# Three chained group-norm convolutions: the order of VectorE's work at a layer's beginning, with ScalarE's and TensorE's order to match

## The chip, the core and the metric

The program runs on one core of a Trainium2 chip. The metric is the device time of one execution in microseconds (us). Before the change it is 1002.47 us, the median of three runs that lie between 1001.99 and 1002.96.

## What is computed

The input is x with batch 4, 512 tokens and 512 channels (16 heads of 32). Four residual layers follow each other, each on a group norm of the stream:

```python
x = x + _L0_conv_ref(_gn(x), gate_w, w1, w2, w3)      # a top-2 mixture of 8 experts
x = x + _L1_conv_ref(_gn(x), w3, w7, w15, w_mix)      # convolutions of 3, 7 and 15 taps over the tokens
x = x + _L2_conv_ref(_gn(x), w3, w7, w15, w_mix)
x = x + _L3_conv_ref(_gn(x), w3, w7, w15, w_mix)

def _gn(v, G=32, eps=1e-05):                          # v: batch, 512 tokens in 32 groups, 16, 32
    g = v.reshape(B_, G, C_ // G, H_, W_)
    m = jnp.mean(g, axis=(2, 3, 4), keepdims=True)
    s = jnp.var(g, axis=(2, 3, 4), keepdims=True)
    return ((g - m) / jnp.sqrt(s + eps)).reshape(v.shape)
```

A convolution layer filters each channel with three causal filters and mixes the 96 results of a head down to 32 channels. The mean and variance of the norm go over 16 tokens and all 512 channels, so the next layer's norm of a batch needs the sums of all heads of that batch.

## The kernel before

`experts_part` computes the mixture until about 655 us of the span. `conv_part` computes the three convolution layers, `l` = 0, 1, 2, after it. Filters and mixing matrix have been multiplied together beforehand, and a head is a chain of matmuls that accumulate in one of five PSUM banks.

**Tasks.** A layer is 22 tasks in the order of `LAYER_ORDER`, one head each (`head(n)`, L1761 to L1806). Heads 11, 12 and 6 come first, and for them the four batches are halved into two pairs: task 0 is head 11 on pair 0, task 1 head 12 on pair 0, task 2 head 6 on pair 0, and tasks 3, 4 and 5 are the same heads on pair 1. Ten heads on all four batches follow (task 6 is head 13), then heads 3, 4 and 5 on pair 0 and again on pair 1. The last three, called TAIL + 3 to TAIL + 5 in the code, are the second pair's last tasks. A task of heads 11 or 12 has three units of 12 matmuls each, every unit on one piece, then 3 matmuls on `shared` and 2 on `single`: 41 in all, 256 columns wide where the task is on one pair. A task of head 6 has 23. Between units, PE may have other work (`between`, L1808).

**Pieces.** A piece is a group of 32 channels, normed and split into a rounded part and the rest. `PIECES` says in which order they are made: 0 to 5 are groups 1 to 6 of pair 0, 6 to 11 the same groups of pair 1, and from 12 on come groups 11, 12, 7, 8, 9 and so on for all batches. Task 0 reads pieces 0, 1, 2, task 1 reads 3, 4, 5, task 2 reads 1, 2, 3, tasks 3 to 5 the same of pair 1, and task 6 reads pieces 14, 15, 16. For a piece, VectorE (DVE) makes the normed values in two instructions (`norm`, L1568 and L1570) into one of two `scaled` buffers, ScalarE (ACT) makes the rounded copy (`high`, L1460), and VectorE subtracts to get the rest (`low`, L1578). `norm(i)` waits until `low(i - 2)` has freed its buffer. GpSimd (POOL) casts parts of finished pieces into `shared` (L1416) and `single` (L1427, L1430).

**Sums and statistics.** VectorE adds a finished task's PSUM bank to the stream (`add`, L1587) and so frees the bank. ACT squares the stream (`square`, L1467), and VectorE reduces the stream and the squares (`reduce`, L1595 and L1600) into one of two `partial` buffers. PE adds such a partial sum up over partitions (`total`, L1758), in seven parts, of which 5 and 6 are the second pair's last two; it does it where its hand-written order says, in `between`. When the last total is there, `stats_begin` (L1609 to L1615, four small instructions on VectorE), `root` (L1471, ACT) and `stats_end` (L1621, VectorE) give mean and deviation for the pair. `norm` of pieces 6 on needs the statistics of pair 1.

Every engine works through its instructions in the order in which they are written. So the order at the beginning of a layer is what the code writes out by hand: on VectorE in the loop that begins at L1662, from L1683 on, on ACT at L1504 to L1512, and on PE by the calls of `total` in `between`, at L1827 and L1828.

Of the kernel before, what the change touches and what calls it, by code (L numbers as in the profile page):

```python
# [103 lines left out]
TAIL = LAYER_TASKS - 6  # L104
EARLY = 6
TASKS = [(l, h, pair) for l in range(LAYERS) for h, pair in LAYER_ORDER]
PIECES = [(j, pair) for pair in range(2) for j in range(1, 7)] + [(j, None) for j in (11, 12, 7, 8, 9, 10, 13, 14, 15, 0)]
# [1119 lines left out]
def conv_part(nc, block, lasting_ctx, acc, out, filters, lasting):  # L1227
# [9 lines left out]
    with ExitStack() as ctx:  # L1237
# [205 lines left out]
        @block.scalar  # L1443
        def _(act):
            def lane_roots(pair):
                act.wait_ge(lane_step, LANE_STEPS * pair + LANE_VARIANCE)
                nc.scalar.activation(lane_std[:, :], lane_var[:, :], ACT.Sqrt).then_inc(lane_root, 1)

            def take_stream(i):
                j, pair = PIECES[i]  # L1450
                act.wait_ge(turned, i + 1)
                nc.scalar.activation(stream[:, j, columns(pair)], turn_ps[i % 2][:, columns(pair)], ACT.Copy).then_inc(streamed, 1)

            def high(l, i):
                j, pair = PIECES[i]
                n = l * len(PIECES) + i
                if l:
                    act.wait_ge(head_done, last_use(l - 1, i) + 1)
                act.wait_ge(normed, n + 1)
                nc.scalar.activation(split_of(j, 0, pair), by_batch(scaled[n % SCALED][:, columns(pair)], pair), ACT.Copy).then_inc(high_ok, 1)  # L1460

            def square(n):
                l, h, pair = TASKS[n]
                act.wait_ge(summed, n + 1)
                if l or SQUARE_AFTER[h]:
                    act.wait_ge(reduced, 2 * (PARTS * l + SQUARE_AFTER[h]))
                nc.scalar.activation(squares[:, SQUARE_AT[h], columns(pair)], stream[:, h, columns(pair)], ACT.Square).then_inc(squared, 1)  # L1467

            def root(l, pair):
                act.wait_ge(stat_step, STAT_FIRST + STAT_STEPS * (2 * (l - 1) + pair) + STAT_VARIANCE)  # L1470
                nc.scalar.activation(std[:, spans(pair)], var[:, spans(pair)], ACT.Sqrt).then_inc(rooted, 1)  # L1471

            def place(n):
                l, h, pair = TASKS[n]
                k = n - (LAYERS - 1) * LAYER_TASKS
                act.wait_ge(unturned, k + 1)
                for b in batches(pair):
                    last = nc.scalar.activation(rowed[:, b, :, h * HD:(h + 1) * HD],
                                                turn_ps[k % 2][:, b * P:(b + 1) * P].rearrange("p (q d) -> p q d", d=HD),
                                                ACT.Identity, bias=lane_group[:, b, 0:1])  # L1480
                last.then_inc(placed, 1)

            lane_roots(0)
            take_stream(0)
            for i in range(HALVES):
                if i + 1 < HALVES and i != 2:
                    take_stream(i + 1)
                high(0, i)
                if i == 2:
                    take_stream(i + 1)  # L1490
            lane_roots(1)
            take_stream(HALVES)
            for i in range(HALVES, len(PIECES)):
                if i + 1 < len(PIECES):
                    take_stream(i + 1)
                high(0, i)
            for l in range(1, LAYERS):
                base = (l - 1) * LAYER_TASKS
                for k in range(TAIL + 3):
                    square(base + k)  # L1500
                root(l, 0)
                for i in range(2):
                    high(l, i)
                square(base + TAIL + 3)  # L1504
                high(l, 2)
                square(base + TAIL + 4)
                square(base + TAIL + 5)
                high(l, 3)
                high(l, 4)
                root(l, 1)  # L1510
                for i in range(5, len(PIECES)):
                    high(l, i)  # L1512
            for n in range((LAYERS - 1) * LAYER_TASKS, LAYERS * LAYER_TASKS):
                place(n)

        @block.vector
        def _(dve):
# [54 lines left out]
            def low(l, i):  # L1572
                j, pair = PIECES[i]
                n = l * len(PIECES) + i
                if l:
                    dve.wait_ge(head_done, last_use(l - 1, i) + 1)
                dve.wait_ge(high_ok, n + 1)
                nc.vector.tensor_tensor(split_of(j, 1, pair), by_batch(scaled[n % SCALED][:, columns(pair)], pair),  # L1578
                                        split_of(j, 0, pair).bitcast(f32), ALU.subtract).then_inc(low_ok, 1)

            def add(n):
                l, h, pair = TASKS[n]
                dve.wait_ge(head_done, n + 1)
                if l == 0:
                    dve.wait_ge(streamed, PIECE_OF[h, pair] + 1)
                x = by_batch(stream[:, h, columns(pair)], pair)
                nc.vector.tensor_tensor(x, x, by_token(head_ps[n % BANKS][:, columns(pair)], pair), ALU.add).then_inc(summed, 1)  # L1587
# [74 lines left out]
            for l in range(1, LAYERS):  # L1662
                base = (l - 1) * LAYER_TASKS
                part = PARTS * (l - 1)
                for k in range(EARLY, TAIL):
                    add(base + k)
                    for r, (end, heads, pair) in enumerate(REDUCTIONS):
                        if end == k:
                            reduce(part + r, base + k, heads, pair)
                add(base + TAIL)  # L1670
                add(base + TAIL + 1)
                reduce(part + 3, base + TAIL + 1, range(3, 5), 0)
                add(base + TAIL + 2)
                reduce(part + 4, base + TAIL + 2, range(5, 6), 0)
                add(base + TAIL + 3)
                stats_begin(l, 0)
                stats_end(l, 0)
                norm(l, 0)
                norm(l, 1)
                low(l, 0)  # L1680
                add(base + TAIL + 4)
                norm(l, 2)
                low(l, 1)  # L1683
                reduce(part + 5, base + TAIL + 4, range(3, 5), 1)
                low(l, 2)
                add(base + TAIL + 5)
                reduce(part + 6, base + TAIL + 5, range(5, 6), 1)
                norm(l, 3)
                norm(l, 4)
                low(l, 3)  # L1690
                stats_begin(l, 1)
                norm(l, 5)
                low(l, 4)
                stats_end(l, 1)
                low(l, 5)
                norm(l, 6)
                for i in range(6, len(PIECES)):
                    if i + 1 < len(PIECES):
                        norm(l, i + 1)
                    low(l, i)  # L1700
                    if i in EARLY_AT:
                        for k in EARLY_AT[i]:
                            add(base + LAYER_TASKS + k)
            base = (LAYERS - 1) * LAYER_TASKS
# [4 lines left out]
        def _(pe):  # L1709
# [98 lines left out]
            def between(n, u):  # L1808

                l, k = divmod(n, LAYER_TASKS)  # L1810
                if l == 0 and k == 0 and u < 3:
                    turn(2 + u)
                    if u == 2:
                        turn(HALVES - 1)
                if l == 0 and k == 2 and u == 1:
                    lane_means(PAIR)
                    lane_means(PAIR + 1)
                if l == 0 and k == 2 and u == 2:
                    lane_deviations(1)
                if l == 0 and 3 <= k < 7 and u < 3:  # L1820
                    for i in TURNS[k, u]:
                        turn(i)
                if l < LAYERS - 1:
                    for part, task, unit in ((0, 11, 1), (1, 15, 1), (2, 18, 2), (3, 19, 1), (4, 19, 3)):
                        if (k, u) == (task, unit):
                            total(l + 1, part)
                if l and k == 0 and u >= 2:  # L1827
                    total(l, 3 + u)  # L1828
                if l == LAYERS - 1:
                    if u == 1 and k >= 12:  # L1830
                        unturn(n - 2)
                    elif 7 <= k < 12 and u < 3:
                        unturn(n - k + 2 * (k - 7) + u - 1)
# [63 lines left out]
```

## Time and profile before

| What | Value |
| --- | --- |
| Median of three runs | 1002.47 us |
| The profiled execution | 1001.91 us |
| Its span, first to last instruction | 1000.2 us |
| Mean granted TensorE clock | 0.999 of full speed |
| PE busy | 980.8 us (98%) |
| DVE busy | 496.9 us (50%) |
| Stretch of the experts | 0 to 655 us |
| First tasks of the second convolution layer | from 782.97 us |
| First tasks of the third convolution layer | from 886.51 us |

The median is 0.56 us above the profiled execution, which has 1.7 us outside its span. The two layer beginnings show the same pattern of instructions. In the timelines a row has its start, its duration, the engine, the line, the operation, and in brackets the idle time before it with what ended it. `x2` means two instructions merged into a row. A matmul's recorded duration overlaps the next one, so PE's pace is read from the distance of the starts.

### The profile page before, as it was taken

Reading aid. Unit: us, or ns where it says so; the run is one execution under the profiler, and the core shown is the slowest. Engines: PE = TensorE matmul, PEld = TensorE weight load, DVE = VectorE, ACT = ScalarE, POOL = GpSimd, SP = SyncE. Lnnn points to the kernel's source line nnn. Section 1 sums busy time; section 2 is a strip of 40 time slices with the busy share of each in tenths; the row PEclk is TensorE's granted clock in tenths of the full one; section 3 lists DMA queues with packets and bytes.
Section 4 is the critical chain, followed back from the end, with each engine's and each line's share of the span. In section 5 each row is a group of like instructions: output and inputs, shape, how many; then the busy total and the mean of one; then the engine's idle time right before and its main releaser. Section 6 shows DMA issues by size and latency. Waiting matters only on the chain.

```text
span 1000.2 us, 14534 instructions
## 1 busy us (share of the span) xinstructions
PE 980.8 (98%) x5093; PEld 826.3 (83%) x5094; DVE 496.9 (50%) x664; ACT 328.5 (33%) x438; POOL 259.6 (26%) x360
## 2 busy tenths in 40 slices
PE   8999999999999999999999999999999999999998
PEld 6788888888888888888888888878888988898887
DVE  6892641462164163155145153167635895499311
ACT  6722531441144252244144143123411222122223
POOL 1102211122121111121111122123624254325531
PEclk9999999999999999999999999999999999999999
DMA  8675479529916958943995995251576556764758
GB/s 341 231 267 184 143 277 384 190 85 401 368 37 252 388 210 317 386 147 119 411 323 185 396 350 154 63 147 51 172 201 169 169 184 195 184 196 147 211 148 231
DMA packets 98212, 225.35 MB, mean 225 GB/s; under 512 B 9984, under 2 KB 64512, under 8 KB 84800
## 3 DMA queue, kind: packets, MB, share of 16 engines
q1 hardware_dynamic: 89952, 201.70, 56.2%
q0 software_dynamic: 8080, 23.07, 9.9%
q8 instruction: 21, 0.34, 0.1%
q14 instruction: 15, 0.12, 0.0%
q10 hardware_dynamic: 144, 0.11, 0.0%
HBM read 129.96 MB, written 99.09 MB: 229 GB/s over the span
## 4 chain that ended last, share of the span: by engine, by line
PE 86%; DVE 7%; DMA 3%; issue 2%; SPq 1%; ACT 1%; POOL 0%; DVEq 0%; ACTq 0%; POOLq 0%
PE gate_ps L1152 19%; PE up_ps L1152 19%; PE y_ps L1143 12%; PE y_ps L1146 6%; PE head_ps L1788 6%; PE head_ps L1784 6%; PE head_ps L1785 6%; PE hT_ps L1177 3%; DVE scaled L1568 2%; DVE split L1578 2%; PE xT_ps L1132 2%; PE head_ps L1804 1%; PE head_ps L1805 1%; PE head_ps L1797 1%; PE head_ps L1796 1%
## 5 line engine op out<-in xcount | busy, mean ns | idle before, releaser
L1152 PE MATMUL gate_ps<-front 128*128 128x512 f32 x560 | 176.0, 396 | 1.2 <-ACT front L659 0.7
L1152 PE MATMUL up_ps<-front 128*128 128x512 f32 x560 | 172.8, 390 | 0.0
L1784 PE MATMUL head_ps<-split,ring 128*128 128x256 f32 (+1 forms) x459 | 158.2, 345 | 3.1 <-ACT split L1460 2.4
L1788 PE MATMUL head_ps<-split,ring 128*128 128x256 f32 (+1 forms) x459 | 155.1, 338 | 2.4 <-DVE split L1578 2.4
L1785 PE MATMUL head_ps<-split,ring 128*128 128x256 f32 (+1 forms) x459 | 153.4, 334 | 0.0
L847 DVE TENSOR_TENSOR hidden<-silu,up_ps 128x1024 f32<-128x1024 f32 x35 | 42.7, 1221 | 209.6 <-ACT silu L678 209.6
L1152 PEld LDWEIGHTS up_ps<-front 128*128 128x128 f32 x560 | 105.2, 188 | 22.2
L574 POOL DMA_INDIRECT acc<-y_row,put x35 | 68.5, 1957 | 209.5 <-ACT y_row L671 208.6
L678 ACT ACTIVATE silu<-gate_ps 128x1024 f32<-128x1024 f32 x35 | 35.8, 1024 | 259.3 <-PE up_ps L1152 259.3
L1152 PEld LDWEIGHTS gate_ps<-front 128*128 128x128 f32 x560 | 102.4, 188 | 20.6 <-ACT front L659 0.9
L1143 PE MATMUL y_ps<-w_hi,hT_hi 128*128 128x512 f32 x280 | 112.3, 401 | 1.2 <-ACT hT_hi L665 1.2
L1143 PE MATMUL y_ps<-w_lo,hT_hi 128*128 128x512 f32 x280 | 109.5, 391 | 0.0
L1788 PEld LDWEIGHTS head_ps<-split,ring 128*128 128x128 f32 x459 | 86.4, 188 | 14.6 <-DVE split L1578 4.7
L1784 PEld LDWEIGHTS head_ps<-split,ring 128*128 128x128 f32 x459 | 86.6, 189 | 12.8 <-issue 3.2
L1785 PEld LDWEIGHTS head_ps<-split,ring 128*128 128x128 f32 x459 | 86.7, 189 | 9.0
L840 DVE TENSOR_TENSOR hT_lo<-hT_ps,hT_hi 128x1024 fp32r<-128x1024 f32 x35 | 42.8, 1222 | 100.6 <-ACT hT_hi L665 100.5
L1587 DVE TENSOR_TENSOR stream<-stream,head_ps 128x256 f32<-128x256 f32 (+1 forms) x66 | 34.4, 537 | 115.9 <-PE head_ps L1805 115.8
L1416 POOL CAST shared<-split 64x1024 fp32r<-64x1024 f32 (+1 forms) x60 | 61.0, 1017 | 111.8 <-issue 45.2
L1152 PE MATMUL up_ps<-front,xT_lo 128*128 128x512 f32 x280 | 86.3, 390 | 0.0
L1152 PE MATMUL gate_ps<-front,xT_lo 128*128 128x512 f32 x280 | 86.3, 389 | 0.0
L1146 PE MATMUL y_ps<-w_hi,hT_lo 128*128 128x512 f32 x280 | 69.3, 390 | 0.0
L985 DVE TENSOR_TENSOR front<-w_raw,front 128x2048 fp32r<-128x2048 f32 x28 | 63.1, 2289 | 12.0 <-ACT front L639 11.8
(248 smaller groups left out, 1442.4 us busy)
## 6 DMA issues: line engine op xcount, KB each, us to landing
filters<-rows SPq DMA_DIRECT2D x48, 1568.0 KB, 18.9
w_raw<-in_w13T SPq DMA_DIRECT2D x32, 1024.0 KB, 11.4
ring<-filters SPq DMA_DIRECT2D x15, 1536.0 KB, 6.9
w_raw<-in_w2T SPq DMA_DIRECT2D x16, 1024.0 KB, 6.0
ring<-filters SPq DMA_DIRECT2D x144, 64.0 KB, 4.1
ring<-filters SPq DMA_DIRECT2D x12, 768.0 KB, 5.1
ring<-filters SPq DMA_DIRECT2D x15, 384.0 KB, 3.9
ring<-filters SPq DMA_DIRECT2D x9, 512.0 KB, 4.8
```

The lines of the kernel that those rows point to most:

```text
L574: pool.indirect_dma_start(out=acc[:, :], out_offset=bass.IndirectOffsetOnAxis(put[:, 0:1].bitcast(u32), 0), in_=y_row[:, :], in_offset=Non ...
L678: nc.scalar.activation(silu[:, :].rearrange("p (a n) -> p a n", a=2), gate_ps[:, :, :], ACT.Silu).then_inc(silu_ok, 1)
L840: nc.vector.tensor_tensor(hT_lo[:, :, :], hT_ps[:, :, :], hT_hi[:, :, :].bitcast(f32), ALU.subtract).then_inc(hT_ok, 1)
L847: nc.vector.tensor_tensor(hidden[:, :].rearrange("p (a n) -> p a n", a=2), silu[:, :].rearrange("p (a n) -> p a n", a=2), up_ps[:, :, :], ...
L985: nc.vector.tensor_tensor(w13_lo[:, k], w13_raw[:, k], w13_hi[:, k].bitcast(f32), ALU.subtract).then_inc(w13_ok, 1)
L1143: nc.tensor.matmul(y_ps[:, :], hT_hi[:, k, :], b[:, k, :], start=(k == 0 and b is w2_hi), stop=False)
L1146: last = nc.tensor.matmul(y_ps[:, :], hT_lo[:, k, :], w2_hi[:, k, :], start=False, stop=(k == KF - 1))
L1152: last = nc.tensor.matmul(o[:, n, :], a[:, k, :], b[:, k, t, n * 512:(n + 1) * 512], start=(k == 0 and a is xT_hi and b is w13_hi), stop=( ...
L1416: nc.gpsimd.tensor_copy(both_parts(shared[half * P // 2:(half + 1) * P // 2, slot], pair), both_parts(split[P // 2:P, j], pair).bitcast(f3 ...
L1784: nc.tensor.matmul(place, kernel_hi, x_hi, start=(u == 0 and a == 0), stop=False)
L1785: nc.tensor.matmul(place, kernel_lo, x_hi, start=False, stop=False)
L1788: nc.tensor.matmul(place, kernel_hi, x_lo, start=False, stop=False)
```

## The change

It concerns the second and third convolution layers (`l` = 1 and 2), at their beginnings, on three engines. On VectorE, `norm(l, 3)` goes ahead of the sum of the second pair's last task, `add(base + TAIL + 5)`; the last reduction, `reduce(part + 6, ...)`, goes behind `low(l, 4)`; and `stats_begin(l, 1)`, which stood between `low(l, 3)` and `norm(l, 5)`, goes behind `low(l, 5)`, directly ahead of `stats_end(l, 1)`. On ACT, `high(l, 3)` goes ahead of the last square, and `high(l, 5)` ahead of the second root. On PE, part 5 is totalled where it was, in task 0 ahead of its third unit, and part 6 no longer in task 0 ahead of its matmuls on `shared`, but in task 1 at the same place. No instruction is added or taken out, and the sizes are the same.

```diff
--- before.py
+++ after.py
@@ -1504,11 +1504,12 @@
                 square(base + TAIL + 3)
                 high(l, 2)
                 square(base + TAIL + 4)
+                high(l, 3)
                 square(base + TAIL + 5)
-                high(l, 3)
                 high(l, 4)
+                high(l, 5)
                 root(l, 1)
-                for i in range(5, len(PIECES)):
+                for i in range(6, len(PIECES)):
                     high(l, i)
             for n in range((LAYERS - 1) * LAYER_TASKS, LAYERS * LAYER_TASKS):
                 place(n)
@@ -1683,16 +1684,16 @@
                 low(l, 1)
                 reduce(part + 5, base + TAIL + 4, range(3, 5), 1)
                 low(l, 2)
+                norm(l, 3)
                 add(base + TAIL + 5)
-                reduce(part + 6, base + TAIL + 5, range(5, 6), 1)
-                norm(l, 3)
                 norm(l, 4)
                 low(l, 3)
-                stats_begin(l, 1)
                 norm(l, 5)
                 low(l, 4)
+                reduce(part + 6, base + TAIL + 5, range(5, 6), 1)
+                low(l, 5)
+                stats_begin(l, 1)
                 stats_end(l, 1)
-                low(l, 5)
                 norm(l, 6)
                 for i in range(6, len(PIECES)):
                     if i + 1 < len(PIECES):
@@ -1824,8 +1825,8 @@
                     for part, task, unit in ((0, 11, 1), (1, 15, 1), (2, 18, 2), (3, 19, 1), (4, 19, 3)):
                         if (k, u) == (task, unit):
                             total(l + 1, part)
-                if l and k == 0 and u >= 2:
-                    total(l, 3 + u)
+                if l and (k, u) in ((0, 2), (1, 3)):
+                    total(l, 5 + k)
                 if l == LAYERS - 1:
                     if u == 1 and k >= 12:
                         unturn(n - 2)
```

## Rows read from the trace of the kernel before

**Rows 1.** The page, part 1: busy time of each engine over the span

```profile
PE 980.8 (98%) x5093; PEld 826.3 (83%) x5094; DVE 496.9 (50%) x664; ACT 328.5 (33%) x438; POOL 259.6 (26%) x360
```

**Rows 2.** PE's waits over the span: waiting line, released by, us in total, times, longest

```profile
PE head_ps L1784 <- ACT split L1460: 2.4, 4, 0.9
PE head_ps L1788 <- DVE split L1578: 2.4, 7, 0.4
```

**Rows 3.** Windows at the second convolution's beginning: us, busy by engine, PEclk, DMA share, GB/s

```profile
788.70:798.00 9.30, 8.58 (x68) 8.00 (x67) 8.89 (x24) 2.87 (x7) 3.22 (x6) 1.00 0.28 77
798.00:811.60 13.60, 13.18 (x110) 12.75 (x108) 13.22 (x24) 4.00 (x7) 7.21 (x10) 1.00 0.57 186
```

**Rows 4.** Timeline of PE there: start us, duration us, line, [idle before]

```profile
782.97 0.28 PE L1784 MATMUL head_ps<-split,ring 128*128 128x256 f32 x1
783.09 0.28 PE L1785 MATMUL head_ps<-split,ring 128*128 128x256 f32 x1
...
788.11 0.39 PE L1758 MATMUL stat_ps<-partial,whole 128*128 128x128 f32 x2
788.25 0.36 PE L1796 MATMUL head_ps<-shared,ring 128*128 128x256 f32 x1
...
789.44 0.36 PE L1784 MATMUL head_ps<-split,ring 128*128 128x256 f32 x1 [0.36 <-ACT split L1460]
...
789.96 0.39 PE L1788 MATMUL head_ps<-split,ring 128*128 128x256 f32 x1
...
791.97 0.39 PE L1788 MATMUL head_ps<-split,ring 128*128 128x256 f32 x1 [0.32 <-DVE split L1578]
```

**Rows 5.** The same timeline where task 6 begins, in both layers

```profile
811.55 0.50 PE L1788 MATMUL head_ps<-split,ring 128*128 128x512 f32 x1 [0.42 <-DVE split L1578]
...
915.16 0.50 PE L1788 MATMUL head_ps<-split,ring 128*128 128x512 f32 x1 [0.42 <-DVE split L1578]
```

**Rows 6.** Timeline of DVE, up to the last sum of the second pair

```profile
779.46 0.22 DVE L1609 COPY mean_c<-stat_ps 128x64 f32<-128x64 f32 x1
...
781.34 0.42 DVE L1568 TENSOR_TENSOR scaled<-stream,mean_c 128x256 f32<-128x256 f32 x1
...
782.14 0.42 DVE L1568 TENSOR_TENSOR scaled<-stream,mean_c 128x256 f32<-128x256 f32 x1
...
786.55 0.41 DVE L1587 TENSOR_TENSOR stream<-stream,head_ps 128x256 f32<-128x256 f32 x1
```

**Rows 7.** Timeline of DVE after it, to the piece that task 6 awaits

```profile
789.49 0.42 DVE L1578 TENSOR_TENSOR split<-scaled,split 128x256 fp32r<-128x256 f32 x1
...
792.85 0.83 DVE L1568 TENSOR_TENSOR scaled<-stream,mean_c 128x256 f32<-128x256 f32 x1
...
795.87 0.43 DVE L1568 TENSOR_TENSOR scaled<-stream,mean_c 128x256 f32<-128x256 f32 x1
...
797.13 0.42 DVE L1568 TENSOR_TENSOR scaled<-stream,mean_c 128x256 f32<-128x256 f32 x1
...
798.84 0.72 DVE L1570 TENSOR_TENSOR scaled<-scaled,rstd_c 128x256 f32<-128x256 f32 x1
...
806.57 0.41 DVE L1587 TENSOR_TENSOR stream<-stream,head_ps 128x256 f32<-128x256 f32 x1
...
810.82 0.69 DVE L1578 TENSOR_TENSOR split<-scaled,split 128x512 fp32r<-128x512 f32 x1
```

**Rows 8.** Timeline of ACT: the rounded copy of piece 3

```profile
788.87 0.43 ACT L1460 ACTIVATE split<-scaled 128x256 fp32r<-128x256 f32 x1 [1.46 <-DVE scaled L1570]
```

**Rows 9.** Timeline of POOL's casts there

```profile
786.75 1.28 POOL L1416 CAST shared<-split 64x512 fp32r<-64x512 f32 x2 [2.74 <-issue]
792.03 1.36 POOL L1416 CAST shared<-split 64x512 fp32r<-64x512 f32 x2 [4.00 <-issue]
...
798.47 1.56 POOL L1416 CAST shared<-split 64x512 fp32r<-64x512 f32 x2 [2.91 <-issue]
...
800.63 0.47 POOL L1430 CAST single<-split 64x256 fp32r<-64x256 f32 x1
```

## The prediction

> **What bounds the kernel now.** I read the busy times first: PE is busy for 98% of the span, DVE for half [rows 1]. So only time in which PE waits can be won, and any new wait of PE is lost. PE's waits over the whole span come next: in the convolutions it waited 2.4 us for rounded copies from ACT and 2.4 us for rests from DVE, in 4 and 7 places [rows 2]. A wait costs somewhat more than its idle time, because the first matmuls after it start further apart. The windows at a layer's beginning tell who is short there: DVE is busy 8.89 of 9.30 us and then 13.22 of 13.60 us at a granted clock of 1.00 for PE, so after task 0 DVE has no slack at all and works through a chain of pieces [rows 3]. Two places of PE's timeline matter. In task 1 it starts at 789.44 after waiting for ACT's copy of piece 3, meets the rest of piece 3 at 789.96 and that of piece 4 at 791.97 [rows 4]. And in task 6 it waits again, at 811.55, for the rest of piece 14; the same wait stands at 915.16 in the third layer [rows 5]. DVE ends that piece at 810.82 + 0.69 = 811.51 [rows 7]. So from task 1 to task 6 the last word is DVE's: whatever PE wins or loses between them, it passes task 6 when DVE has made piece 14.
>
> **What is won in task 1.** Task 0's last five matmuls begin at 788.25; the second starts 0.20 later and the rest at the pace of 0.12 (783.09 less 782.97), so task 1 could have begun at 788.93. Total 6 ahead of them costs 0.14 and 0.08 of pace; moved away, task 1 could begin at 788.71 [rows 4]. Piece 3's first instruction now stands where the add stood, at 786.55 [rows 6] instead of behind add and reduction, and its copy, which ACT began at 788.87 [rows 8], comes near 787.9. PE's start at 789.44 becomes 788.71: 0.73 won. Undisturbed, its third matmul follows at 788.95, when the rest of piece 3 must be there. The norms take 0.80 for a pair of instructions (782.14 less 781.34), the add 0.33, the two norms of pieces 3 and 4 and the add together 1.93: rest 3 begins at 786.55 + 1.93 = 788.5 and ends by 788.95. But POOL casts from 786.75 to 788.03 [rows 9], and beside a cast a DVE instruction of 0.42 took 0.72 or 0.83 [rows 7]. Bounds for this wait of PE are therefore 0 and 0.75; I take 0.5, nearer to the upper, because the cast lies beside the very norms. The old wait at 791.97 (by the pace it was due 12 matmuls after 789.96, at 791.5) goes: rest 4 now precedes the reduction and both statistics. Up to here PE is about 1.0 us ahead.
>
> The Trainium skill (SBUF — State Buffer, section Who interferes with whom) says that a DVE instruction with two SBUF inputs and a GpSimd one that reads SBUF hold the shared port exclusively, so that the later is blocked whole. The 0.72 and 0.83 agree with that [rows 7, 9]; by it my wait would be 0.75 and not 0.5, which would make the sum 0.5 us larger over both layers.
>
> **What the change adds: a wait of DVE for PE.** `stats_begin(l, 1)` waits for total 6. Before, PE did this at 788.11 [rows 4], long before DVE asked for it. Now it stands behind 36 matmuls of task 1: 788.71 + 36 × 0.12 = 793.0, with the wait above between 793.0 and 793.75, and it lasts 0.39. It ends between 793.4 and 794.15. DVE is at it early: its work up to low 5 is the old work less the statistics (norm 6 began at 792.85 [rows 7] behind all of it, and the statistics' five instructions took some 1.4 of that, as they did from 779.46 to 781.34 less the pause for the root [rows 6]), so it is through near 791.5 and stands still for about 2 us. Queued behind it on DVE is everything: the statistics, and then pieces 6 to 14 and the adds. From total to norm the path is 1.88 (779.46 to 781.34 in the first pair, with ACT's root in it [rows 6]) plus 0.05 for the signal (rest 3 ended at 789.91 [rows 7], PE went on at 789.96 [rows 4]). Norm 6 starts between 795.3 and 796.1 instead of 792.85; by my 0.5 it is 795.8, 2.95 later (2.5 to 3.25).
>
> **What comes back on the way.** The chain norm 6, norm 7, low 6 took 795.87 - 792.85 = 3.02 because POOL cast from 792.03 on beside it [rows 7, 9]. Those casts serve tasks 1 and 2 and are over before 795 now. Undisturbed it is two norm pairs of 0.80 and the rest of a period of 1.26 (797.13 less 795.87) less 0.80, so 2.06: 0.96 comes back. Later casts don't: that of 798.47 [rows 9] follows rest 8 and moves with it. So piece 14 is later by 2.95 - 0.96 = 2.0 us, bounds 1.5 and 2.3. That is PE's loss by task 6, since the 1.0 won in task 1 ends in waits: in task 3 for piece 6 (PE is there near 797, at 788.71 + 0.5 + 64 matmuls of 0.12 + 0.2 for the total, its rest is ready at 795.8 + 2.0 = 797.8), for task 3's cast into `single`, which ended at 801.10 [rows 9] and now near 803.1, and in task 5 for the bank that add 0 frees, at 806.98 [rows 7] and now near 809. Even with all of them PE reaches task 6 near 812, before the piece at 813.5. Behind task 6 DVE, POOL and the filter loads stand to PE as before, as both have shifted by the same 2.0.
>
> **The sum.** The layers show the same pattern, so 2 × 2.0 = 4.0 us, with bounds 3.0 and 4.6. Against the profiled execution it is 1001.91 + 4.0 = 1005.9; the 1.7 us outside the span don't change. The median of the runs is 0.56 above that execution, so I expect a median of 1006.5.
>
> The other edits cost nothing by themselves. Moving `high(l, 3)` ahead of the last square delays a square that now has until low 4, some 2 us. `high(l, 5)` ahead of the root costs nothing because the root has to wait for total 6 anyway; were the total early, it would put one copy of 0.43 [rows 8] ahead of the root. SP has no order of its own in this: the ring loads wait for finished tasks, and tasks 3 to 5 finish less than 2 us later than before while their users start 2 us later.
>
> **The rivals.**
> - *The chain closes up behind the wait* (no difference). If more of the crowding between casts and norms went than the 0.96, piece 14 would be late by 0 to 1 us and the total +0 to +2, about 1003.5. For it: DVE instructions beside casts took up to twice as long [rows 7]. Against it: the remaining casts start from DVE's own pieces and so keep their place.
> - *Task 1's win holds* (faster). It decides at piece 14: the rest has to be ready ahead of the old 811.51 by as much as PE has won. This wants the wait of DVE hidden, total 6 done by some 791, and then PE would keep about 1.3 us a layer (the 0.73 at 789.44, 0.1 at 789.96 and 0.5 at 791.97 [rows 4]) or 2.6 in all: 999.9. Against it: PE can't be through 36 matmuls of task 1 by then, and DVE has no idle time to take up 3 us [rows 3].
> - *Later waits add up* (slower still). If the bank or a cast came after piece 14, or the signal path of the statistics took longer, it would be 3 to 4 us a layer, 1008.5 to 1010.5. Against it: 1.5 us between PE's arrival and the piece.
> - *The change doesn't do what it says*: that piece 3 isn't early after all, because ACT or the buffer holds it. Then PE is late at total 6 as well, and the result goes to the rival before it.
>
> **How the numbers follow.** Forecast (1005.5 to 1007.1): 0.68. Slower by 2 to 3 us or by up to 5.5: 0.09 and 0.07. Closed up: 0.09, of which I count nearly all as no difference. Faster: 0.07. The measurement tells 0.2%, about 2 us. So faster 0.07, same 0.09, slower 0.84. The range takes in the bounds of the sum, the mild case and most of the worse ones, 1003.7 to 1008.5; what is left out is the two cases of no loss and the far one, under 0.2.
>
> **What would show it.** In the timeline of DVE after: idle time of about 2 us ahead of L1609 for pair 1, released by PE's L1758, twice. Norm 6 starts 2.5 to 3.3 us later than before. On PE: no wait for ACT in task 1, new waits in tasks 3 and 5 (L1788 for DVE, L1804 for POOL, and one for the add of L1587), and a wait of over 1 us in task 6 where it was 0.42. PE's waits for L1578 and for the add together grow by more than those for L1460 shrink. The forecast is wrong if DVE doesn't idle at L1609, or if task 6's matmul of 811.55 comes before 812.5.

## The result, and the profile after

The changed kernel takes 1005.88 us (median of 11 runs, 1005.03 to 1007.50) against 1001.99 us before (median of 11 runs beside them). The ratio is 1.0039 with a 95% interval of 1.0032 to 1.0047: slower by 3.9 us. Its profiled execution has a span of 1004.8 us. The span is 4.6 us longer than before, but 0.6 us of that was there ahead of the first changed instruction (task 0 of the second layer begins at 783.57, before at 782.97 [rows 4]); in the executions profiled below, task 0 began anywhere from 782.07 to 786.17 with nothing changed ahead of it. So I compare two distances from here on. The *stretch* goes from task 0's first matmul to task 6's third one, which waits for the rest of piece 14: 28.58 us before, 30.55 after in the second layer, and 28.65 and 30.59 in the third. That is 1.97 + 1.94 = 3.9 us, the whole loss. The *period* goes from task 0 of the second layer to task 0 of the third: 103.54 before, 105.51 after. All of what the stretch loses arrives a layer later.

The page of the changed kernel has almost the same PE work, and as with [rows 1], it doesn't tell where the time is:

```profile
PE 983.6 (98%) x5093; PEld 827.3 (82%) x5094; DVE 495.4 (49%) x664; ACT 328.3 (33%) x438; POOL 259.6 (26%) x360
```

PE's waits over the span, to be read beside [rows 2] (waiting line, released by, us in total, times, longest; every line number above 1507 is one higher than before):

```profile
PE head_ps L1789 <- DVE split L1579: 2.9, 5, 1.1
PE head_ps L1785 <- ACT split L1460: 1.7, 2, 0.9
...
PE head_ps L1805 <- POOL single L1430: 1.2, 3, 0.4
...
PE head_ps L1785 <- issue: 1.1, 2, 0.5
```

The wait for ScalarE's copies in task 1 is gone, 0.7 us. In its place stand 0.5 us more for rests from VectorE with a longest one of 1.1, 0.8 more for the cast into `single` (it stood at 0.4, once), and 1.1 us in two places that the view puts down to "issue". The timeline of VectorE tells what is behind them (start us, duration us, engine, line, idle before in brackets):

```profile
787.60 0.72 DVE L1571 TENSOR_TENSOR scaled<-scaled,rstd_c 128x256 f32<-128x256 f32 x1
...
789.45 0.42 DVE L1579 TENSOR_TENSOR split<-scaled,split 128x256 fp32r<-128x256 f32 x1
...
791.37 0.41 DVE L1601 TENSOR_REDUCE partial<-rowed 128x64 f32<-128x256 f32 x1
791.70 0.44 DVE L1579 TENSOR_TENSOR split<-scaled,split 128x256 fp32r<-128x256 f32 x1
794.51 0.23 DVE L1610 COPY mean_c<-stat_ps 128x64 f32<-128x64 f32 x1 [2.37 <-PE stat_ps L1759]
...
796.39 0.42 DVE L1569 TENSOR_TENSOR scaled<-stream,mean_c 128x256 f32<-128x256 f32 x1
...
798.44 0.42 DVE L1569 TENSOR_TENSOR scaled<-stream,mean_c 128x256 f32<-128x256 f32 x1
...
813.38 0.68 DVE L1579 TENSOR_TENSOR split<-scaled,split 128x512 fp32r<-128x512 f32 x1
```

This answers [rows 6 and 7]. Low 5 is done at 792.14. Then VectorE stands idle for 2.37 us, until PE has made the total that `stats_begin` (now L1610) reads. Norm 6 begins at 796.39, by this execution's offset of 0.6 the same as 795.79, where it was 792.85. Norm 8, which began 3.02 us behind norm 6 before, comes 2.05 behind it. Piece 14's rest ends at 813.38 + 0.68 = 814.06, which is 813.46 less the offset, and was 811.51.

On PE, beside [rows 4 and 5]:

```profile
789.60 0.28 PE L1785 MATMUL head_ps<-split,ring 128*128 128x256 f32 x1
...
789.93 0.38 PE L1789 MATMUL head_ps<-split,ring 128*128 128x256 f32 x1
...
794.09 0.38 PE L1759 MATMUL stat_ps<-partial,whole 128*128 128x128 f32 x2
...
798.46 0.39 PE L1789 MATMUL head_ps<-split,ring 128*128 128x256 f32 x1
...
803.73 0.38 PE L1805 MATMUL head_ps<-single,ring 128*128 128x256 f32 x1 [0.39 <-POOL single L1430]
...
809.65 0.36 PE L1785 MATMUL head_ps<-split,ring 128*128 128x256 f32 x1 [0.54 <-issue]
...
814.12 0.50 PE L1789 MATMUL head_ps<-split,ring 128*128 128x512 f32 x1 [1.05 <-DVE split L1579]
```

```profile
919.67 0.50 PE L1789 MATMUL head_ps<-split,ring 128*128 128x512 f32 x1 [1.04 <-DVE split L1579]
```

Task 1 begins at 789.60, which is 789.00 less the offset, instead of 789.44, and doesn't wait for ScalarE. Total 6 stands behind the third unit at 794.09. Task 2 began 0.96 us earlier after task 0's first matmul than before. Then come new holes: piece 6's rest at 798.46 (the first matmul of task 3 at 797.95 and the third 0.51 later instead of 0.24), the cast at 803.73, task 5 at 809.65, which is 0.10 after the first add (the one that frees its bank) ended, and task 6's 1.05 us, in the second and third layer alike. POOL's casts beside it:

```profile
787.35 1.44 POOL L1416 CAST shared<-split 64x512 fp32r<-64x512 f32 x2 [2.74 <-issue]
...
794.04 0.39 POOL L1430 CAST single<-split 64x256 fp32r<-64x256 f32 x1
```

The casts that serve tasks 1 and 2 are over at 794.43, two microseconds ahead of norm 6.

### The profile page after: what moved, and what is told of

It reads as the page before. It is cut to its first block, busy times and chain, and to the rows that moved or that the text cites. A ratio compares the mean times of both kernels' runs of the same rounds, so it can differ in the third digit from the quotient of the medians.

```text
span 1004.8 us, 14534 instructions
## 1 busy us (share of the span) xinstructions
PE 983.6 (98%) x5093; PEld 827.3 (82%) x5094; DVE 495.4 (49%) x664; ACT 328.3 (33%) x438; POOL 259.6 (26%) x360
## 4 chain that ended last, share of the span: by engine, by line
PE 88%; DVE 5%; DMA 3%; issue 2%; ACT 1%; POOL 0%; SPq 0%; DVEq 0%; ACTq 0%; POOLq 0%
PE gate_ps L1152 18%; PE up_ps L1152 18%; PE y_ps L1143 12%; PE head_ps L1789 7%; PE head_ps L1785 6%; PE head_ps L1786 6%; PE y_ps L1146 6%; PE hT_ps L1177 3%; PE xT_ps L1132 1%; DMA normal<-rows 1%; DVE split L1579 1%; DVE scaled L1569 1%; PE head_ps L1805 1%; PE head_ps L1797 1%; PE head_ps L1806 1%
```

## The experiments

Each is timed against the kernel before on the same chip as itself; e1 to e4, e5 to e7 and e8 to e11 shared a chip each. "Time" is the ratio to the kernel before with its 95% interval; stretch and period are from the profiled execution and are much finer than the times. The same kernel on another chip gave the same distances within 0.03 us (the change and e11).

| Kernel | Stretch us | Period us | Time against before |
| --- | --- | --- | --- |
| before | 28.58 | 103.54 | 1 |
| the change | 30.55 | 105.51 | 1.0039 (1.0032 to 1.0047) |
| e1_total_unit2 | 29.15 | 104.15 | 1.0005 (0.9996 to 1.0014) |
| e2_total_unit1 | 28.51 | 103.47 | 0.9999 (0.9989 to 1.0009) |
| e3_wait_alone | 31.40 | 106.08 | 1.0036 (1.0023 to 1.0049) |
| e4_piece3_alone | 28.79 | 103.73 | 1.0005 (0.9996 to 1.0014) |
| e5_before_rest14 | 28.04 | 103.40 | 0.9995 (0.9984 to 1.0005) |
| e6_after_rest14 | 29.33 | 105.39 | 1.0033 (1.0020 to 1.0045) |
| e7_unit1_rest14 | 27.75 | 103.51 | 0.9990 (0.9981 to 0.9998) |
| e8_unit1_rest14_cast | 27.74 | 102.87 | 0.9985 (0.9976 to 0.9995) |
| e9_before_rest14_cast | 28.01 | 102.91 | 0.9982 (0.9971 to 0.9993) |
| e10_after_rest14_cast | 29.34 | 104.84 | 1.0028 (1.0017 to 1.0040) |
| e11_after_again | 30.54 | 105.54 | 1.0034 (1.0023 to 1.0044) |

### The total's place in the changed kernel

Two kernels leave the changed order of VectorE and ScalarE alone and shift only PE's total 6, by one unit and by two.

```diff
-                if l and (k, u) in ((0, 2), (1, 3)):
+                if l and (k, u) in ((0, 2), (1, 2)):      # e1; e2 has (1, 1)
                     total(l, 5 + k)
```

> The changed kernel with part 6 totalled in task 1 ahead of its third unit (12 matmuls earlier). I call the stretch the time from task 0's first matmul to task 6's third one, which waits for the rest of piece 14: 28.58 us before, 30.55 after, in the second layer. Theory (VectorE's wait for the total is what costs, and it reaches the end through the chain of pieces up to 14): the total ends 12 x 0.12 = 1.4 us earlier, VectorE's idle time ahead of the statistics falls from 2.37 to about 0.95 us, the stretch is 29.1, and the time is 1.1 us above the kernel before instead of 3.9. Rival (the new order of norms, adds and reduction costs by itself, whatever the total does): the stretch stays near 30.5 and the time near +3.9 us. Rival (the waits of PE in tasks 3 and 5 are what costs): they shrink only in part, +2.5 us or more.

```profile
791.97 0.23 DVE L1610 COPY mean_c<-stat_ps 128x64 f32<-128x64 f32 x1 [0.94 <-PE stat_ps L1759]
...
811.62 0.50 PE L1789 MATMUL head_ps<-split,ring 128*128 128x512 f32 x1 [1.05 <-DVE split L1579]
```

VectorE's idle time fell from 2.37 to 0.94 us, and the stretch to 29.15: 1.43 us less idle, 1.40 us less stretch. The first rival is out, since the order of VectorE and ScalarE was left alone. The second had forecast 2.5 us or more; the period gives a loss of 0.61 a layer. On PE it was the waits in task 3 that went; task 5 waited 0.54 us for its bank, as in the changed kernel, and task 6 its 1.05 us. All of these end when VectorE or what hangs on it is done, so e1 alone doesn't tell PE's waits from VectorE's chain; e4 below, where a wait of PE cost nothing, does. The loss of both layers is then 2 × 0.61 = 1.2 us; the times can't tell it from none.

> The changed kernel with part 6 totalled in task 1 ahead of its second unit (24 matmuls earlier). Theory: PE now comes to the total before the reduction has ended and waits some 0.6 us for it, VectorE no longer idles ahead of the statistics except for the root (0.32 us), norm 6 begins 2.1 us earlier than in the changed kernel, but some of it beside casts again. Stretch 28.4 to 28.9, time -0.3 to +0.6 us against the kernel before: the whole loss is gone though all of VectorE's and ScalarE's new order is still there. Rival (the order costs by itself): +3.9 us stays.

```profile
791.66 0.22 DVE L1610 COPY mean_c<-stat_ps 128x64 f32<-128x64 f32 x1 [0.22 <-PE stat_ps L1759]
...
791.13 0.49 PE L1759 MATMUL stat_ps<-partial,whole 128*128 128x128 f32 x2 [0.45 <-DVE partial L1601]
...
811.39 0.50 PE L1789 MATMUL head_ps<-split,ring 128*128 128x512 f32 x1 [0.63 <-DVE split L1579]
```

PE waited for the reduction, VectorE idled 0.22 us, and the stretch is 28.51, 0.07 under that of the kernel before. The two kernels together show that the loss follows the place of one total: 2.0 us a layer, 0.6 or none. They also show something about the rest of the change: with its loss taken out it wins nothing that these figures tell from zero.

### The wait by itself, in the kernel before

```diff
-                if l and k == 0 and u >= 2:
-                    total(l, 3 + u)
+                if l and (k, u) in ((0, 2), (1, 1)):
+                    total(l, 5 + k)
```

> The kernel before, with nothing changed but the place of total 6: in task 1 ahead of its second unit instead of in task 0. Theory: the statistics, which VectorE began at 789.82, have to wait until PE has done 12 matmuls of task 1 and the total, near 791.7. All that is queued behind them moves by 1.9 us and its casts with it, so nothing comes back: stretch 30.4, time +3.8 us. Rival (the total's place is of no matter, the order is): stretch 28.6, time unchanged within 0.5 us.

```profile
791.72 0.23 DVE L1609 COPY mean_c<-stat_ps 128x64 f32<-128x64 f32 x1 [1.78 <-PE stat_ps L1758]
...
793.88 0.39 PE L1788 MATMUL head_ps<-split,ring 128*128 128x256 f32 x1 [1.96 <-DVE split L1578]
...
795.08 0.41 PE L1784 MATMUL head_ps<-split,ring 128*128 128x256 f32 x1
795.29 0.41 PE L1785 MATMUL head_ps<-split,ring 128*128 128x256 f32 x1
```

The first half came as expected: VectorE idled 1.78 us until 791.72. The second half was larger, a stretch of 31.40 and not 30.4. The rows say why. PE waited 1.96 us for the rest of piece 4, and after it the matmuls of 256 columns start 0.21 us apart (795.29 less 795.08) and not 0.12. The windows (columns as in [rows 3]; PEclk is the third from the end) give the granted clock:

```profile
791.90:794.40 2.50, 0.54 (x5) 0.53 (x5) 2.33 (x9) 0.69 (x2) 0.46 (x1) 1.00 0.01 3
794.40:797.80 3.40, 3.40 (x18) 3.40 (x18) 3.30 (x7) 0.89 (x2) 2.75 (x6) 0.51 0.00 0
797.80:800.00 2.20, 2.20 (x20) 2.20 (x19) 2.10 (x6) 0.44 (x1) 0.00 (x0) 0.98 0.00 0
```

From 794.4 to 797.8 PE was granted 0.51 of full speed, the lower of its two levels (1.2 of 2.4 GHz), after it had been busy for 0.54 of 2.50 us. That agrees with the Trainium skill (TensorE: Matmul & The Clock Gate, section Part 1), by which the gate passes half of the clock pulses when PE has been little busy. The stretch of 3.4 us holds 16 starts at 0.21; at 0.12 they would have taken 1.9, so the clock cost 1.5 us, and PE passed task 6 without any wait, by then late through itself and not through VectorE. Twice the period's difference is 5.1 us, and this execution took 1006.98 us against the 1001.81 of the kernel before, 5.2 us more, at a mean granted clock of 0.995 over its span. It was the slowest of five. The others lie between 1005.27 and 1005.95, three of them at a mean clock of 0.998 or 0.999, and the ratio of the medians is +0.36% or 3.6 us, which is near the 3.8 expected from the wait alone. So the fall of the clock most likely isn't part of e3's ordinary time; without traces of the other four that isn't shown.

### The moved piece by itself

```diff
                 low(l, 2)
+                norm(l, 3)
                 add(base + TAIL + 5)
                 reduce(part + 6, base + TAIL + 5, range(5, 6), 1)
-                norm(l, 3)
```

On ACT, `high(l, 3)` goes ahead of the last square as in the change. Total 6 stays in task 0.

> The kernel before, with piece 3 alone moved: its norm ahead of the last sum of the second pair, its rounded copy ahead of the last square; total 6 stays in task 0. Theory (VectorE's chain up to piece 14 decides, and its work is only swapped): task 1 no longer waits for ScalarE, but PE waits about 0.9 us for the later reduction at total 6, and whatever is won ends in task 6. Stretch 28.5 to 28.9, time 0 to +0.5 us. Rival (what task 1 wins is kept): -1.3 us. Rival (PE's new wait in task 0 is a loss of its own): +1.5 us or more.

```profile
789.92 0.49 PE L1758 MATMUL stat_ps<-partial,whole 128*128 128x128 f32 x2 [0.77 <-DVE partial L1600]
...
793.05 0.38 PE L1788 MATMUL head_ps<-split,ring 128*128 128x256 f32 x1 [0.31 <-DVE split L1578]
...
812.65 0.50 PE L1788 MATMUL head_ps<-split,ring 128*128 128x512 f32 x1 [0.39 <-DVE split L1578]
```

Task 1 no longer waits for ScalarE, but PE waits 0.77 us at the total. The stretch is 28.79 (0.2 longer, since the norm now lies beside a cast), and the time is not distinguishable from before. What task 1 won was not kept, and PE's new wait in task 0 cost nothing: both ended in the wait of task 6, which stood at 0.39 as before.

### Taking the wait of task 6 away

Here the rest of piece 14 is made ahead of the norm of piece 15, about 1.3 us earlier, in the kernel before (e5), in the changed kernel (e6) and in e2's (e7):

```diff
-                    low(l, i)
+                    if i != 14:
+                        low(l, i)
                     if i in EARLY_AT:
                         for k in EARLY_AT[i]:
                             add(base + LAYER_TASKS + k)
+                    if i == 13:
+                        low(l, 14)
```

> The kernel before, with the rest of piece 14 made ahead of the norm of piece 15 and not behind it. Theory (task 6 waits for VectorE's chain only): the rest is ready about 1.3 us earlier, at some 810.1, PE needs it at 810.98 by its pace, so its wait in task 6 goes: the stretch from task 0's first matmul to task 6's third falls from 28.58 to 28.0 us and the time by 2 x 0.57 = 1.1 us. Piece 15 still comes in time. Rival (task 6's wait only passes on to piece 15 or 16): no change of the time, a wait a unit or two later.

```profile
819.55 0.61 POOL L1430 CAST single<-split 64x512 fp32r<-64x512 f32 x1
...
820.21 0.50 PE L1807 MATMUL head_ps<-single,ring 128*128 128x512 f32 x1 [0.46 <-POOL single L1430]
```

The stretch did what was expected, 28.04, and the period hardly changed: 103.40. Of 0.54 us won, 0.40 were given back before the next layer, and the rows show the first place: at the end of task 6 PE waits 0.46 us for POOL's last cast into `single`. In the kernel before, the same place looks like this:

```profile
819.77 0.61 POOL L1430 CAST single<-split 64x512 fp32r<-64x512 f32 x1
...
820.09 0.39 PE L1798 MATMUL head_ps<-shared,ring 128*128 128x512 f32 x1
820.43 0.50 PE L1804 MATMUL head_ps<-single,ring 128*128 128x512 f32 x1
```

The matmul was due at 820.09 + 0.23 = 820.32, the cast ended at 820.38, and PE took it at 820.43. This is a second bound, and in the kernel before it already held PE up by 0.1 us, so that whatever is won ahead of it is given back there. That is where e5's 0.40 us went: its cast came 0.12 us earlier after task 0 than before, and the period fell by 0.14. The time is within the interval of no change. So the rival came true in kind: the wait passed on, to POOL and not to a piece.

> The changed kernel with the same move of piece 14's rest ahead of the norm of piece 15. Theory: the rest is ready 1.3 us earlier while VectorE idles as long as before ahead of the statistics. PE then is held back by itself and by the bank that the first add frees; the stretch falls from 30.55 to about 29.35 us, the time from +3.9 to about +1.5 us against the kernel before. Rival (VectorE's wait costs by itself and not through piece 14): the time stays at +3.9 us.

```profile
816.05 0.50 PE L1792 MATMUL head_ps<-split,ring 128*128 128x512 f32 x1 [0.19 <-DVE split L1579]
...
822.87 0.50 PE L1808 MATMUL head_ps<-single,ring 128*128 128x512 f32 x1 [0.67 <-POOL single L1430]
```

The stretch fell to 29.33 as expected, and the time didn't follow: the period is 105.39. PE waited 0.19 us for piece 15 and 0.67 us for the cast. My theory was short of a step: the cast hangs on VectorE's pieces 15 and 16 through the casts into `shared` ahead of it, so VectorE's lateness reaches PE there too. By the time the rival came nearer (3.3 us above the kernel before, where it said 3.9 and I 1.5), by the stretch it didn't.

> The changed kernel with total 6 in task 1 ahead of its second unit and the rest of piece 14 ahead of the norm of piece 15. Theory: with VectorE's idle time gone and task 6 no longer waiting, what is won in task 1 by the early pieces is kept at last: stretch 27.75 us instead of 28.58, time 1.7 us below the kernel before, and below the kernel before with the early rest alone (-1.1). Rival (the early pieces bring nothing in any setting): the same as that one, -1.1 us.

The stretch was 27.75, as expected, and the period 103.51, that of the kernel before. The same cast cost a wait of 0.67 us there. Against e6, the same kernel with the total 24 matmuls later, the period is 1.88 us shorter. The time was 1.0 us below before, nearer to the rival's 1.1 than to my 1.7, though the interval (0.2 to 1.9 us below) holds both.

### Taking the second bound away as well

Task 6's cast into `single` needs piece 14 alone and stood behind two casts that need piece 16. POOL now does it first, in the second and third layer:

```diff
-                    if n == 0:
-                        tail(l * LAYER_TASKS)
+                    if n == 0 or (l and n == 6):
+                        tail(l * LAYER_TASKS + n)
                     for i in range(len(SHARES)):
                         ...
-                    if n:
+                    if n and not (l and n == 6):
                         tail(l * LAYER_TASKS + n)
```

> The run with total 6 ahead of task 1's second unit and the rest of piece 14 early (stretch 27.75 us as expected, but time only 1 us below the kernel before), and in addition task 6's cast into single, which needs piece 14 alone, ahead of the casts into shared, which need pieces 15 and 16. Theory (there are two bounds in task 6, VectorE's rest of piece 14 and, 9 us on, POOL's cast into single, which ended 0.05 us before PE took it already in the kernel before, so that what is won before it is returned there): the wait of 0.67 us at that matmul goes and the win of the stretch is kept. From task 0 to task 0 of the next layer 102.7 us instead of 103.54, time 1.7 us below the kernel before. Rival (PE is held by its own pace or by the filter loads further on in the layer): 103.5 us, time as without the move.

```profile
814.51 0.50 PE L1792 MATMUL head_ps<-split,ring 128*128 128x512 f32 x1 [0.17 <-DVE split L1579]
```

The period fell to 102.87, 0.64 us under e7's: the cast had been holding it. The time is 0.9985, which can't be told from e7's 0.9990. Expected were 102.7; what is missing lies at the rest of piece 15, for which PE waits 0.17 us in the row.

> The kernel before with the rest of piece 14 early and task 6's cast into single early. Theory: both bounds of task 6 are moved away, the 0.54 us that the early rest won per layer are kept: stretch 28.04 us, from task 0 to the next layer's task 0 103.0 us instead of 103.54 before and 103.40 with the early rest alone, time 1.1 us below the kernel before. Rival (a third bound right behind): 103.4 us.

```profile
809.97 1.01 POOL L1430 CAST single<-split 64x512 fp32r<-64x512 f32 x1 [0.61 <-DVE split L1578]
815.63 2.96 POOL L1416 CAST shared<-split 64x1024 fp32r<-64x1024 f32 x2 [4.66 <-issue]
...
818.75 0.45 PE L1799 MATMUL head_ps<-shared,ring 128*128 128x512 f32 x1
...
819.51 0.40 PE L1807 MATMUL head_ps<-single,ring 128*128 128x512 f32 x1
```

The cast into `single` now ends at 810.98, 8.5 us before PE reads it. The casts into `shared` end at 818.59, and PE takes its first matmul on them at 818.75, 0.23 us after the one before and so at its pace: they are close, but don't hold it up yet. The next bound in task 6 is the rest of piece 15, on VectorE, by 0.1 us here and more in e8 and e10. The period is 102.91 and the time 0.9982 with an interval that ends below 1: this version, without any part of the change, is faster than both kernels, by 1.8 us against the kernel before (twice the period's 0.63 is 1.3). With the change's early pieces in it (e8) it is no faster, 102.87. The early cast without the early rest was not run.

> The changed kernel with the rest of piece 14 early and task 6's cast into single early. Theory: VectorE idles 2.4 us ahead of the statistics as in the changed kernel, but neither bound of task 6 hands that on in full; what stays are the waits of tasks 3 and 5. Stretch 29.35 us as without the cast's move, and now kept: from task 0 to task 0 104.3 us instead of 105.5, time 1.5 us above the kernel before instead of 3.9. Rival (the cast isn't the second bound): 105.4 us, +3.8 us.

```profile
815.78 0.50 PE L1792 MATMUL head_ps<-split,ring 128*128 128x512 f32 x1 [0.44 <-DVE split L1579]
```

The period fell by 0.55 to 104.84, half of what I expected: now PE waited 0.44 us for the rest of piece 15, next on VectorE's chain. The time, 1.0028, is 2.8 us above the kernel before instead of the 1.5 expected, and can't be told from e6's 1.0033. The right kernel to compare with is e8, which differs only in the total's place: 104.84 against 102.87 is 1.97 us, the whole loss of the change. The late total costs the same in all three settings, 105.51 - 103.47 = 2.04 (the change and e2), 105.39 - 103.51 = 1.88 (e6 and e7) and 1.97 here. What e6 and e10 won over the changed kernel is what the early rest and the early cast win in any case. The loss doesn't go away with them because every piece behind the statistics is late, and not one only.

> The changed kernel itself on the same chip as these runs: from task 0 to task 0 105.5 us, 3.9 us above the kernel before. If it comes out nearer to the kernel before here, the differences of the other runs have to be read against it.

On this chip the changed kernel showed the same distances, 30.54 and 105.54, and 1.0034.

## Why the prediction was right

*The bound.* That VectorE's chain of pieces has the last word from task 1 to task 6 held: e4 shifted waits on PE in both directions without moving task 6 by more than 0.2 us, and e1 moved VectorE's idle time and task 6 together, 1.43 and 1.40. One thing in it was too narrow: it took the rest of piece 14 for the place that decides. In the kernel before the wait of 0.42 us there could be taken away with 0.14 us to show for it (e5), because the cast at the end of task 6, which hangs on VectorE's next pieces, already held PE up as well.

*The win in task 1.* Foreseen was a start at 788.71 and a third matmul at 789.45 (0.5 us late); less the offset it was 789.00 and 789.33. Task 2 began 0.96 us ahead, where the prediction had PE about 1.0 ahead less 0.2 for the total. The sum is near, its parts are not: most of the delay lay ahead of task 1, about 0.2 us at the cast into `shared` in task 0, and the wait for the rest of piece 3 itself was 0.1 us (0.33 from the first matmul to the third, instead of 0.24). The second instruction of norm 3 took 0.72 us beside that cast (787.60 in the rows), and the cast itself took 1.44 instead of 1.28 [rows 9]. I had counted what the cast does to the norm and not what the norm does to the cast. The Trainium skill (SBUF — State Buffer, section Who interferes with whom) has both sides: whichever instruction comes first blocks the other, and a reduction on VectorE never takes part. The rows agree in kind. Norm 3's first instruction began ahead of the cast and held it, its second was held in turn, and the reduction at 791.37, beside a cast that began at 791.25, took its usual 0.41. Rest 5 beside the same pair of casts, an instruction with two inputs, took only 0.44, so lying beside a cast doesn't always lengthen. The size that I had derived from the rule, a wait of 0.75, was too high: the third matmul came 0.38 after 788.95, and 0.29 of that was task 1's late start.

*The wait of VectorE for PE.* Total 6 was expected to end between 793.4 and 794.15 and ended at 794.47, 793.87 less the offset. Idle time: foreseen about 2, measured 2.37. The path from there to norm 6 was foreseen at 0.05 + 1.88; from 794.47 it took 1.92. Norm 6: foreseen 795.8, measured 795.79.

*What comes back.* Foreseen 0.96, measured 3.02 - 2.05 = 0.97. The casts of tasks 1 and 2 were over, as expected, and nothing more came back, so the rival of a chain that closes up fell.

*Piece 14 and the waits between.* Foreseen 813.5, measured 813.46. The waits in tasks 3 and 5 stand where they were foreseen, the one in task 5 under "issue" and not under the add. One of the signs failed as it was worded: the waits for rests and for the add were to grow by more than those for ScalarE's copies shrink, and in the view they grew by 0.5 us (none stands under the add) against 0.7. With the 1.1 us that the view has under "issue", where task 5's first matmul came 0.10 us after the add in both layers, they grew by 1.6. What closes the account are the distances of PE's starts: 0.96 us ahead at task 2, 0.58 behind at task 4, 1.34 behind at task 6 and 1.97 at its third matmul.

*The sum.* 2 × 2.0 = 4.0 us foreseen, 3.9 measured by the stretches and 3.9 by the medians. The forecast of 1006.5 lies 0.6 us above the measured 1005.88, mostly because it stood on a median of 1002.47 for the kernel before, which was 1001.99 in the runs beside the result. One step in it was right by luck: that behind task 6 everything stands as before. It does, but because a second bound at the end of task 6, the cast, was shifted by the same VectorE chain. I hadn't seen it, and the times expected of e5, e6 and e7 were off for that reason. The rival by which task 1's win holds fell: PE was 0.96 us ahead at task 2 and lost it by task 4.

## What to carry to other kernels

Work that one engine does early for another is worth nothing if a wait is put in the chain that binds: moving a total 41 matmuls later (the last 5 of task 0 and 36 of task 1) gave VectorE 2.4 us of idle time ahead of everything that it still had to do, and this decided, while the waits that PE lost in task 1 had never been on the path. Before an order is changed, follow each engine's queue to the next place where they meet and ask who arrives last there; a wait upstream of that place can be free, as PE's 0.77 us in e4 were. And where a bound is taken away, look for the next one a few microseconds on before counting the gain: here the second, on another engine, already held PE up by 0.1 us, so that moving the first alone brought 0.14 us a layer and moving both 0.63. And compare a repair with a kernel that has the same repair: against the kernel before, e10 seemed to have got rid of a third of the loss, against e8 of none.

## What the runs showed of the hardware that was not expected

In e3, with PE busy for 0.54 of 2.50 us around a wait of 1.96, the granted clock was 0.51 for the next 3.4 us, and 0.53 for 3.5 us at the same place in the third layer. In the changed kernel PE was busy for 1.55 of 2.60 us around its longest wait, 1.05 us, and the clock stayed at 1.00:

```profile
812.40:815.00 2.60, 1.55 (x8) 0.98 (x8) 2.50 (x5) 0.68 (x1) 0.00 (x0) 1.00 1.04 389
```

So in that execution the fall of the clock cost about 1.5 us in each layer beyond the wait. It was one execution of five, and the times of the others don't suggest that all had it. And a cast on POOL beside a VectorE norm is lengthened as well (1.44 for 1.28 us), which delayed PE by about 0.2 us at the cast's reader in task 0, a place that the change doesn't touch.
